# FFN weights turned on TensorE during the latent attention, query tiles prepared inside the cross-attention loop, and latent projections split around the last tile

**Trace summary.** How to read it: one execution, slowest core, us unless ns; L and a number is a source line. 1 busy time by engine, 2 the same in 40 slices (tenths; PEclk the granted TensorE clock), 3 DMA queues, 4 the chain that set the end, 5 groups by cost and what they waited for, 6 DMA issues and landing times. The chain is left out here.

```text
span 1909.5 us, 46556 instructions
## 1 busy us (share of the span) xinstructions
PE 1813.8 (95%) x16704; PEld 1155.4 (61%) x16704; DVE 1271.3 (67%) x2122; ACT 849.0 (44%) x1824; POOL 676.2 (35%) x702
## 2 busy tenths in 40 slices
PE   3799999999999999996999999999999999899998
PEld 3577767766766776774365555556565555454553
DVE  8566666666566666664377777777777775479874
ACT  5466666666666666664323233232323233241111
POOL 4677777777777777752000000000000000000000
PEclk9899999999999999998999999999999999999999
DMA  4233434443444444331412121211111110010000
GB/s 149 84 112 116 117 118 118 119 124 116 118 120 120 123 120 122 103 84 40 149 45 68 60 59 55 68 60 51 47 49 51 49 40 21 13 65 6 12 11 17
DMA packets 118316, 148.78 MB, mean 78 GB/s; under 512 B 48064, under 2 KB 80448, under 8 KB 118272
## 3 DMA queue, kind: packets, MB, share of 16 engines
q1 hardware_dynamic: 112128, 115.45, 21.0%
q0 software_dynamic: 6144, 32.79, 4.9%
HBM read 106.50 MB, written 35.40 MB: 74 GB/s over the span
## 5 line engine op out<-in xcount | busy, mean ns | idle before, releaser
L1446 DVE CUSTOM_DVE_ANT_0 shift<-scores,maskrow 128x1601 f32<-128x1601 f32 x256 | 467.7, 1827 | 316.5 <-PE scores L1345 316.5
L1490 ACT ACTIVATE probsT<-tring 128x512 f32<-128x512 f32 (+1 forms) x896 | 444.3, 571 | 152.6 <-PE tring L1366 135.8
L1258 POOL TENSOR_SCALAR shift<-shift,negmax 128x1601 f32<-128x1601 f32 x256 | 410.5, 1607 | 202.2 <-DVE negmax L1446 198.2
L508 PE MATMUL rope_ps<-xT,wslot 128*128 128x512 f32 x1024 | 467.7, 600 | 4.7 <-DMA wslot<-in_wq_rope 4.7
L1366 PE MATMUL tring<-ident,shift 128*128 128x128 f32 x3072 | 393.2, 278 | 10.9 <-POOL shift L1258 8.3
L1366 PEld LDWEIGHTS tring<-ident,shift 128*128 128x128 f32 x3072 | 334.6, 141 | 49.4 <-ACT probsT L1490 14.2
L508 PEld LDWEIGHTS rope_ps<-xT,wslot 128*128 128x128 f32 x1024 | 185.0, 190 | 204.0 <-issue 203.9
L489 POOL COPY vpair<-vnat 64x32 f32 (+1 forms) x256 | 53.0, 207 | 670.2 <-PE out_ps L544 616.9
L1345 PE MATMUL scores<-kslot,qslot 96*128 96x512 bf16 (+1 forms) x1024 | 218.7, 336 | 13.4 <-DVE negmax L1446 7.6
L688 ACT ACTIVATE aprobs<-aprobs 128x512 f32<-128x512 f32 x128 | 80.6, 630 | 258.4 <-DVE aprobs L618 258.4
L1380 PE MATMUL opsum<-probsT,vslot 128*17 128x256 f32 x3072 | 185.6, 380 | 0.6 <-issue 0.6
(11 more groups left out here) (152 smaller groups left out, 1947.6 us busy)
## 6 DMA issues: line engine op xcount, KB each, us to landing
kparts_scratch<-kpart POOLq DMA_DIRECT2D x48, 400.2 KB, 4.9
kslot<-kparts_scratch SPq DMA_DIRECT2D x128, 150.1 KB
wslot<-in_wq_rope SPq DMA_DIRECT2D x64, 256.0 KB, 2.6
vslot<-in_ctx_v SPq DMA_DIRECT2D x128, 110.5 KB, 2.2
kfull<-in_ctx_kT POOLq DMA_DIRECT2D x16, 800.5 KB, 8.3
kslot<-kparts_scratch SPq DMA_DIRECT2D x128, 100.1 KB
wdeq_scratch<-wdone SPq DMA_DIRECT2D x28, 256.0 KB, 2.0
wslots<-wdeq_scratch SPq DMA_DIRECT2D x28, 256.0 KB, 3.0
```

The source lines that it names most:

```text
L508: last = nc.tensor.matmul(rope_ps[half][:], wslot[s][:, ch, :], xT[:, ch, half * 512:(half + 1) * 512], start=(ch == 0), stop=(ch == DC - 1))
L1258: g.tensor_scalar(shift[j][:, 0:CTX_LEN], shift[j][:, 0:CTX_LEN], -1.0, negmax[:, j:j + 1], ALU.mult, ALU.add).then_inc(moved, 1)
L1446: v.tensor_tensor_reduce(out=shift[j][:, 0:CTX_LEN], in0=sc_flat[:, 0:CTX_LEN], in1=maskrow[:], scale=-1.0, scalar=3.0e38, op0=ALU.add, op ...
L1490: a.activation(dst, src, ACT.Exp).then_inc(exped, 1)
```

**Timings so far.**

- Median of 3 runs: 1911.43 us (1910.68 to 1912.64)
- Profiled execution: 1911.09 us, span 1909.5 us
- TensorE busy: 1813.8 us (95%)
- VectorE / ScalarE / GpSimd busy: 1271.3 / 849.0 / 676.2 us
- TensorE busy in 69 to 845 us (cross-attention loop): 759.47 of 776.00 us
- TensorE busy in 890 to 1640 us (latent part): 734.09 of 750.00 us
- Moved by DMA: 148.78 MB

**Reference program.**

```python
def reference(x, ctx, mask, ...):                    # x 16x64x512, ctx 16x1601x128, all f32
    x = x + xattn(layernorm(x), ctx, ctx, mask)      # 32 query heads of 16, 8 key/value heads, 1601 keys
    x = x + latent_attn(layernorm(x), ...)           # 128 heads: 4 content + 64 rope columns; then @ Wo
    x = x + ffn(layernorm(x), W0, b0, W1, b1)        # 512 -> 1792 -> 512, gelu
    return x
# ffn: W0, W1, x and h go through fp8 per row and 128 columns (scale = amax / 448), then f32 products
# W0 1792x512 and W1 512x1792 arrive with the contraction along columns, so each 128x128 block is turned
```

**Modification.** Three stages are changed.

- Cross-attention: the first block normalises and turns the queries of tile 0 alone (four tasks of 128 columns); the statistics of the others are kept. Each of the other 28 tasks is done inside the loop: five VectorE operations make the terms, eight bf16 transposes on TensorE write into the `opsum` bank, and ScalarE copies them out between its exponentials. Batch 0's keys are cast by ScalarE and subtracted by VectorE in halves, and not by GpSimd.
- Latent projections: seven tiles are normalised without waiting for the last tile's cross-attention, and the two projections of the first half of the tokens run before the last two tiles are turned.
- FFN weights: the scratch in HBM is gone. In each second latent step TensorE turns a finished piece (four transposes into a buffer of the probabilities' transposes) and ScalarE copies it to `wT`. The FFN starts with six head projections in six banks, and the first tile's quantisation runs among them; the last tile is finished in two halves.

```diff
@@ latent projections, TensorE
-            for i in range(PAIRS):
+            def turn(i):
                 pe.wait_ge(xn_ready, i + 1)
...
-            pe.wait_ge(tr_copied, PAIRS)
+            for i in range(EARLY - 1):
+                turn(i)
             pe.wait_ge(w_in, 16 * 7)
-            for q in range(4):
+            for q in proj_order:
+                if q == 1:
+                    for i in range(EARLY - 1, PAIRS):
+                        turn(i)
+                pe.wait_ge(tr_copied, PAIRS if q % 2 else PAIRS // 2)
@@ latent attention, TensorE
+            def turn_piece(k, q):
+
+                pe.wait_ge(piece_chain, Q_STAGES * k + Q_STAGES)
+                pe.wait_ge(pt_ready[0], q)
+                for j in range(PIECE):
+                    last = nc.tensor.transpose(tr_ps[0][:, j, :], wdone[:, j * P:(j + 1) * P], ident[:])
+                last.then_inc(piece_turned, 1)
@@ step, between turn(q - 1, 1) and score(q, s)
+                if piece is not None:
+                    turn_piece(piece, q)
@@ latent attention, ScalarE, at the step's end
+            def copy_piece(k):
+                act.wait_ge(piece_turned, k + 1)
+                dst = wT[:, bass.ds(k, 1), :].rearrange("p o (c n) -> p (o c) n", c=PIECE)
+                nc.scalar.copy(dst, tr_ps[0][:]).then_inc(piece_copied, 1)
@@ FFN, VectorE
-            for i in range(PAIRS):
-                dve.wait_ge(wo_ready, i + 1)
...
-            for i in range(LAG):
-                quantise_x(i)
+            add_heads(0)
+            add_heads(1)
+            norm(0)
+            quantise_x(0)
+            add_heads(2)
+            add_heads(3)
+            quantise_x(1)
+            add_heads(4)
+            add_heads(5)
+            norm(1)
+            quantise_x(LAG)
             dve.wait_ge(b_in, 32)
             add_bias(0)
-            quantise_x(LAG)
             quantise_h(0)
+            add_heads(6)
+            add_heads(7)
+            norm(2)
@@ FFN, TensorE
-            for i in range(PAIRS):
-                turn(heads_out[:, i, :], "heads", i, 0)
+            for i in range(EARLY):
+                turn_heads(i)
                 if i >= 1:
                     project(i - 1)
-            project(PAIRS - 1)
-            for k in range(W_FIRST):
-                turn_weights(k)
-            pe.wait_ge(wo_added, PAIRS)
-            for i in range(LAG):
-                turn_x(i)
-                for g in range(len(spans)):
-                    up(i, g)
-            for k in range(W_FIRST, PIECES):
-                turn_weights(k)
+            turn_heads(EARLY)
+            project(EARLY - 1)
+            turn_heads(EARLY + 1)
+            turn_x(0)
+            for g in range(len(spans)):
+                up(0, g)
+                if g == 1:
+                    turn_x(1)
+            project(EARLY)
+            project(EARLY + 1)
+            for g in range(len(spans)):
+                up(1, g)
@@ cross-attention, loop, TensorE
+            def turn_queries(n, pair):
+
+                pe.wait_ge(q_ready, n - QUARTERS + 1)
+                if pair is None:
+                    pe.wait_ge(cleared, 1)
+                else:
+                    pe.wait_ge(outT_ready, pair + 1)
+                for h in range(2 * REP):
+                    last = nc.tensor.transpose(q_ps[:, h, :], q_terms[:, h].rearrange("p a d -> p (a d)"), identb[:])
+                last.then_inc(q_turned, 1)
...
+                if task is not None:
+                    turn_queries(task, pair if known(k - 3) else None)
                 if k % 2 == 0 and known(k - 1):
                     turn(i - 1, k - 1, range(TAIL, CHUNKS))
+                if task is not None:
+                    pe.wait_ge(q_evac, task - QUARTERS + 1)
                 if k % 2 == 0 and known(k - 3):
                     back(pair)
@@ cross-attention, loop, ScalarE (even steps)
                     if known(k - 1):
-                        for chunk in range(CHUNKS):
+                        for chunk in range(TAIL):
+                            exp(i - 1, k - 1, chunk)
+                    if task is not None:
+                        take_queries(task)
+                    if known(k - 1):
+                        for chunk in range(TAIL, CHUNKS):
                             exp(i - 1, k - 1, chunk)
```

More of the change, by code:

```diff
@@ L60 @@
 FIRST_STEPS = 8
+QUARTERS = 4
+TASKS = PAIRS * QUARTERS
+FIRST_TASKS = 2 * QUARTERS
+QUERY_STAGES = 4
+TASK_LOOPS = (TASKS - FIRST_TASKS) // 2
 def wait_count(eng, sem, value):
@@ L219, in phase_latent_projections @@
         lat = sb("lat", [P, TOK])
-        cstage = [sb(f"cstage{i}", [P, TOK]) for i in range(8)]
+        cstage = [wT[:, 2 * i:2 * i + 2, :].rearrange("p a n -> p (a n)") for i in range(8)]
         bn, mv = sb("bn2", [P, PAIRS, 6]), sb("mv2", [P, PAIRS, 2])
@@ L294, in link, with normalise @@
                 dve.wait_ge(chain, n[0])
[L295 to L301, removed]
-            for i in range(PAIRS):
+            def normalise(i):
                 if i >= 2:
@@ L320, in _ @@
         def _(act):
-            act.wait_ge(var_ready, 1)
-            nc.scalar.activation(std[:], var[:], ACT.Sqrt).then_inc(std_ready, 1)
-            for i in range(PAIRS):
-                act.wait_ge(tr_ready, i + 1)
-                nc.scalar.copy(t["xT"][:, :, i * P:(i + 1) * P],
-                               ps[i % 2][:].rearrange("p (c n) -> p c n", c=DC)).then_inc(tr_copied, 1)
+            for turn, (lo, hi) in enumerate(((0, EARLY), (EARLY, PAIRS))):
+                act.wait_ge(var_ready, turn + 1)
+                nc.scalar.activation(std[:, lo:hi], var[:, lo:hi], ACT.Sqrt).then_inc(std_ready, 1)
+                for i in range(0 if turn == 0 else EARLY - 1, EARLY - 1 if turn == 0 else PAIRS):
+                    act.wait_ge(tr_ready, i + 1)
+                    nc.scalar.copy(t["xT"][:, :, i * P:(i + 1) * P],
+                                   turn_ps(i)[:].rearrange("p (c n) -> p c n", c=DC)).then_inc(tr_copied, 1)
             for q in range(0, 4, 2):
-                act.wait_ge(mm_ready, q + 1)
+                act.wait_ge(mm_ready, proj_order.index(q) + 1)
                 copy_projection(nc.scalar, q).then_inc(copied_act, 1)
@@ L574, in _ @@
             step(1, 1, second=True)
-            with pe.Fori(2, NPAIR - 1, 2) as q:
+            for q in range(2, TURN_AT):
+                step(q, q % 2)
+            for k in range(2):
+                for s in range(2):
+                    step(TURN_AT + PIECE_STEPS * k + s, s, piece=None if s else k, piece_before=k if s else None)
+            with pe.Fori(2, PIECES) as k:
+                for s in range(2):
+                    step(PIECE_STEPS * k + TURN_AT + s, s, piece=None if s else k, piece_before=k if s else None)
+            with pe.Fori(TURN_AT + PIECE_STEPS * PIECES, NPAIR - 1, 2) as q:
                 for s in range(2):
@@ L712, in step @@
                     rope_copy(q, s, 1)
+                if piece is not None:
+                    copy_piece(piece)
             step(0, 0, first=True)
             step(1, 1, second=True)
-            with act.Fori(2, NPAIR - 1, 2) as q:
+            for q in range(2, TURN_AT):
+                step(q, q % 2)
+            with act.Fori(0, PIECES) as k:
+                for s in range(2):
+                    step(PIECE_STEPS * k + TURN_AT + s, s, piece=None if s else k)
+            with act.Fori(TURN_AT + PIECE_STEPS * PIECES, NPAIR - 1, 2) as q:
                 for s in range(2):
@@ L730, in sem @@
             return c.enter_context(nc.semaphore(name))
[L731 to L734, removed]
+        wo, b0, b1, wT = (ahead[name] for name in ("wo", "b0", "b1", "wT"))
+        wo_in, b_in = ahead["wo_in"], ahead["b_in"]
+        headsT = sb("headsT", [P, 2, DC, P])
         rowT = sb("rowT", [P, 2, DC, P])
@@ L761, in phase_ffn, with project_ps @@
         LAG = 2
-        turns = [("heads", i, 0) for i in range(PAIRS)] + [("weights", k, 0) for k in range(W_FIRST)]
-        turns += [("x", i, 0) for i in range(LAG)] + [("weights", k, 0) for k in range(W_FIRST, PIECES)]
+        EARLY = 6
+        norm_groups = ((0, 2), (2, EARLY), (EARLY, PAIRS))
+        last_halves = (slice(0, DM // 2), slice(DM // 2, DM))
+        w1T = wT[:, W0_PIECES:, :].rearrange("p k n -> p (k n)").rearrange("p (r c n) -> p c r n", c=FC, n=P)
+        def project_ps(i):
+            return (up_ps + down_ps + down_ps)[i]
+        turns = [("heads", i, 0) for i in range(PAIRS)] + [("x", i, 0) for i in range(LAG)]
         for i in range(PAIRS):
@@ L776, in _ @@
         def _(sp):
[L777 to L780, removed]
+            for i in range(PAIRS - 1):
                 sp.wait_ge(y_ready, i + 1)
                 sp.dma_start(out_tiles[i], X[:, i, :]).then_inc(y_stored, 16)
-            sp.wait_ge(y_stored, 16 * PAIRS)
+            for k, cols in enumerate(last_halves):
+                sp.wait_ge(y_ready, PAIRS + k)
```

(175 more changed lines are left out.)

333 lines of the change are left out of this document (165 added, 168 removed).

**Estimate beforehand.** TensorE was taken to bound the kernel almost everywhere, busy 1813.8 of 1909.5 us. The terms 25 - 19 + 3 - 13 + 21 gave 17 us gained, so 1894 us, range 1883 to 1904.

**Effect.** Run time went up by 3.9%.

The changed kernel takes 1986.43 us (median of 4 runs, 1984.21 to 1988.82) against 1911.06 us before: a ratio of 1.0393, 95% interval [1.0375, 1.0411]. It is 75 us slower than before; 1894 us was forecast. The profiled execution took 1984.34 us, with a span of 1982.8 us.

What follows compares the result with a forecast made beforehand.

Steps and rivals of the forecast that it cites:

- what a query task costs in the loop: Cross-attention loop: 28 query tasks cost about 15 us of transposes plus about 4 us of stalls, 19 us lost.
- the way to end slower: Cross-attention loop: VectorE's five operations and ScalarE's copy break the score-maxima exchange, over 2 us a task, about 1920 us; slower: 0.04.
- Preparing one tile ahead of the loop: Start of the kernel: first scores at about 27 us instead of 52.76 us, 25 us gained.
- The latent projections around the last tile: Projections: no waiting for the last tile's addition and statistics, two projections cover that tile; 3 us gained.
- The 28 weight pieces turned in the latent steps: Latent loop: 112 weight transposes, 15.7 us as busy time, cost somewhat less when packed closely; 13 us lost.
- The feed-forward without them: Feed-forward: 20 us vanish, the last tile gives 2 us, VectorE's crowded first tiles take about 1 back; 21 us gained.
- the bank shared by query transposes and output sums: Cross-attention loop: opsum hand-over between TensorE and ScalarE, and the copy between exponentials, stall it; at least 1960 us without four operations.
- any five more operations break the exchange of scores and maxima: Cross-attention loop: five extra VectorE operations break the exchange, held up or not; over 1940 us with GpSimd waiting; slower: 0.04.

**Why the prediction was wrong.**

**The main cause.** The kernel became 75 us slower because the small VectorE operations that now prepare query tiles inside the cross-attention loop wait for GpSimd's running instruction. Their wait delays the mask and maximum that TensorE needs before the next scores. With the same work in another order, GpSimd waiting until VectorE's five operations are done (and the first 80 units of its loop written out), the kernel takes 1904.54 us instead of 1986.43 us. The five operations' busy time falls from 122.9 to 44.7 us, TensorE's wait for the maxima from 71.7 to 5.9 us (7.6 us before the change), and the stretch from the first to the last score matmul from 928.6 to 847.0 us.

The Trainium skill states this rule (SBUF — State Buffer, Who interferes with whom): VectorE and GpSimd share a pair of ports to SBUF as an exclusive lock for a whole instruction, taken by a VectorE operation that has two SBUF inputs (against a GpSimd instruction that reads SBUF) or runs in a mode that uses two ports, which copies, casts and tensor_scalar can enter; "Issue order, not op shape, decides who blocks." The trace agrees: in the changed kernel the two casts and the first subtraction had medians of 0.98 to 1.71 us, and 0.29 to 0.36 us where GpSimd was made to wait. With tensor_scalar in their place, GpSimd not waiting, the medians were 1.04 to 1.71 us and the shortest took 0.35 to 0.48 us.

**The step that failed: what a query task costs in the loop.** The forecast was 19 us for 28 tasks: 15 us of transposes (28 of 32 tasks at 18.3 us for all are 16.0 us, so 1 us is a slip) and 4 us of stalls around ScalarE's copy. It gave VectorE's operations no price in the sum (VectorE was busy 1271.3 of 1909.5 us before), and it named them only in the way to end slower, at over 2 us a task and about 1920 us. That price was inconsistent and too low: 28 tasks of 2 us are 56 us in place of 19, which makes 1931 us. Measured were 110.0 us, 3.9 us a task, by which the stretch from the first to the last score matmul grew:
- 14.1 us are transposes, copies and the first of the five operations (with the other four left out, the stretch takes 832.7 us against 818.6 us before). The price of TensorE's and ScalarE's part, 19 us, was somewhat high.
- 14.3 us more come with the other four at their short durations and GpSimd waiting for them (847.0 against 832.7 us). TensorE's waits for GpSimd's subtractions were 13.3 us against 4.6 us with the four left out, so some 9 us of it go with GpSimd's later start; the rest was not separated.
- 81.6 us are the waits for GpSimd with what follows from them (928.6 against 847.0 us), 2.9 us a task.

**The price could be seen before.** VectorE's idle stretch between two masks was a gap only for operations that GpSimd doesn't hold up. The trace before had the sign in its first block, where small VectorE operations ran beside GpSimd's split of the keys. Of the timeline of the kernel before:

```profile
13.04 1.70 POOL L1005 TENSOR_TENSOR kfull<-kfull,kpart 128x801 f32<-128x801 f32 x1
13.45 1.32 DVE L1140 TENSOR_SCALAR var<-mv 128x8 f32<-128x8 f32 x1
...
16.66 0.17 DVE L1146 TENSOR_SCALAR newt<-newt 128x8 f32<-128x8 f32 x1
...
16.86 3.83 DVE L1147 TENSOR_TENSOR rstd<-rstd,newt 128x8 f32<-128x8 f32 x1
17.30 3.36 POOL L1008 TENSOR_TENSOR kpart<-kfull,kpart 128x800 bf16<-128x800 f32 x2
```

A tensor_scalar of 8 columns took 1.32 us and ended 0.03 us after GpSimd's instruction; the same operation took 0.17 us in the later stages, beside no GpSimd work. A product of 8 columns took 3.83 us and ended 0.03 us after GpSimd's pair of instructions, against 0.168 us later. This product started 0.44 us ahead of the pair, so its row doesn't fit a plain order of starts; GpSimd was issuing a transfer from 16.71 us on, and what held the product up was not tried. The loop before had no cast, tensor_scalar or two-input operation between SBUF tiles on VectorE: the masks read the scores from PSUM and took 1.826 to 1.829 us each beside a busy GpSimd.

**TensorE's clock followed.** In 100 to 640 us the granted clock was a mean 0.94 in the changed kernel and 1.00 before, between the levels of 2.4 and 1.2 GHz, and TensorE was busy 474.38 us instead of 528.66 us of 540 us. After the last query task, in 640 to 700 us of the changed kernel, TensorE was busy 57.52 of 60 us and the clock was 1.00. With GpSimd waiting, it was 1.00 in 29 to 564 us too. The lower clock came with TensorE's pauses; its part of the 81.6 us wasn't measured by itself. TensorE's busy time for the same 16732 matmuls was 29.1 us longer than with GpSimd waiting (1840.6 against 1811.5 us), of which the clock's share was not parted from that of matmuls that followed each other less closely.

**The steps that held.** Preparing one tile ahead of the loop moved the first scores from 52.8 to 29.2 us, 23.6 us against 25 forecast. The latent projections around the last tile gained 3.0 us against 3 forecast, which is in part luck: in the profiles of the five experiments, where this part is unchanged, the same stretch gained 1.3 to 3.1 us. The 28 weight pieces turned in the latent steps cost 13.6 us against 13 forecast, with TensorE busy 703.78 of 707 us there: in a full loop, moved work costs its own time. The feed-forward without them is 23.7 us shorter against 21 forecast; its parts were not measured by themselves. By these four, 36.7 us were gained, and the loop lost three times that.

**The rivals.** That the bank shared by query transposes and output sums stalls TensorE and ScalarE is out: with four of VectorE's operations left out and every transpose and copy kept, the kernel took 1891.00 us, and with one head of eight turned and copied but VectorE's work kept, 1969.56 us (one run). That any five more operations break the exchange of scores and maxima is out at this size too: with all five kept and not held up, the kernel took 1904.54 us, 0.34% less than before.

**What to carry to other kernels.**

Before small VectorE operations are put into a gap of a loop, look what GpSimd runs in that gap: in this kernel, casts, tensor_scalar and two-input operations between SBUF tiles cost what was left of GpSimd's instructions beside them, not their own length. Compare the minimum and the median of such a group, since the wait stands in the busy time and not in the idle time. If the work must stay there, let the engine with slack wait: here one wait on GpSimd gave back 82 us.

**What the runs showed that was not expected.**

A tensor_scalar with one tensor input and scalars read per partition is held up like the others (minimum 345 ns, median 1390 ns for 128 columns). The order within a task matters: the first of the five, which starts some 0.27 us ahead of GpSimd's subtraction, never took over 0.53 us in the changed kernel, while the second, 0.1 us behind GpSimd's start, had a median of 1.71 us. GpSimd pays little in return: its two subtractions took 3.53 us with two VectorE operations waiting beside them, and 3.39 us without. So a chain of such operations takes turns with GpSimd: the three long ones of that task took 1.71, 1.68 and 1.68 us, about one GpSimd instruction each.

The operations that were held up with a single input are also the quick ones. The shortest casts took 293 and 359 ns for 256 and 384 columns, and the shortest tensor_scalar 345, 411 and 478 ns for 128, 256 and 384: both grow by about 66 ns for 128 columns. An operation on two f32 tiles took 291 ns for 128 columns and 0.69 us for 512, about 133 ns for 128 columns. Reading the scalars per partition did not take this rate away; such an operation took 0.12 us longer than a cast of its size.
